# Layer 0's front: one root chain for 16 tiles, and a softmax subtraction behind the mask

## The diff under test

The first half's four groups are added first, and one chain works out the roots of all 16 tiles; it raises `x_scaled` by two, so both pairs of groups are released by it. In `choose`, the subtraction that the softmax's exponentials need comes behind the mask for the first half (`part` 0), of both layers; for the second half it stays where it was.

```diff
-                def x_scales(pair):
-                    t0, t1 = 2 * pair * TPG, 2 * (pair + 1) * TPG
+                def x_scales(pair, pairs=1):
+                    t0, t1 = 2 * pair * TPG, 2 * (pair + pairs) * TPG
...
                     nc.vector.scalar_tensor_tensor(shift_x[:, t0:t1], mean[:, t0:t1], -1.0, rstd[:, t0:t1], ALU.mult,
-                                                   ALU.mult).then_inc(x_scaled, 1)
+                                                   ALU.mult).then_inc(x_scaled, pairs)
...
                     first = B[:, :, 0:1].broadcast_to([P, PT, E])
-                    nc.vector.tensor_tensor(g, L[:, :, 0:E], first, ALU.subtract).then_inc(shifted, 1)
+                    if part:
+                        nc.vector.tensor_tensor(g, L[:, :, 0:E], first, ALU.subtract).then_inc(shifted, 1)
...
                     dve.sem_inc(mask_ready, 1)
+                    if not part:
+                        nc.vector.tensor_tensor(g, L[:, :, 0:E], first, ALU.subtract).then_inc(shifted, 1)
...
                 if gated:
-                    together(adds(0, 1))
-                    together(x_scales(0), adds(2, 3))
-                    together(x_scales(1), adds(4, 5))
+                    together(adds(0, 1, 2, 3))
+                    together(x_scales(0, 2), adds(4, 5))
                     together(x_scales(2))
```

## The program it belongs to

```python
x = x + _layernorm(_L0_attn_ref(_layernorm(x, axis=-1), ...), axis=-1)
x = x + _layernorm(_L0_ffn_ref(_layernorm(x, axis=-1), ...), axis=-1)

def _L0_ffn_ref(x, router_w, router_bias, gate_w, up_w, down_w, sgate_w, sup_w, sdown_w):
    ...
    logits = flat.astype(jnp.float32) @ router_w.T + router_bias
    scores = jax.nn.softmax(logits, axis=-1)
    topk_scores, topk_idx = jax.lax.top_k(scores, TOPK)
    topk_scores = topk_scores / jnp.clip(topk_scores.sum(axis=-1, keepdims=True), 1e-12, None)
    ...
    out = (sel * topk_scores.astype(flat.dtype)[:, :, None]).sum(axis=1)
    out = out + jax.nn.silu(flat @ sgate_w.T) * (flat @ sup_w.T) @ sdown_w.T
```

## Baseline

| | before |
|---|---|
| median of 3 runs | 1235.91 us (1235.47 to 1236.03) |
| profiled execution, its own time | 1231.35 us |
| profiled execution, span | 1229.0 us |
| mean granted TensorE clock | 0.842 |
| TensorE busy | 883.6 us (72%) |
| VectorE busy | 754.1 us (61%) |
| ScalarE busy | 657.7 us (54%) |
| GpSimd busy | 512.4 us (42%) |

### Its profile

The page is one execution under the profiler, slowest core; times in us unless marked ns, Lnnn a source line. Parts: engine busy times, 40 slices in busy tenths (PEclk is TensorE's granted clock), DMA queues, the critical chain, the costliest instruction groups (busy, mean ns, idle before and its releaser), DMA issues. The chain is left out here.

```text
span 1229.0 us, 19811 instructions
## 1 busy us (share of the span) xinstructions
PE 883.6 (72%) x5650; PEld 684.0 (56%) x5652; DVE 754.1 (61%) x2375; ACT 657.7 (54%) x1352; POOL 512.4 (42%) x634
## 2 busy tenths in 40 slices
PE   3796666664439999929981466777569999999910
PEld 2633455553328889929970233444458977777710
DVE  5489699998765655102675799999877410016336
ACT  4355777774833236616651577776765555555500
POOL 0003555554146666643775774000005662046055
PEclk9998777776559999969995778798868999999965
DMA  7950000000501136436751111000040222223032
GB/s 211 289 163 0 1 0 0 0 0 19 226 28 45 45 119 197 144 103 186 200 157 50 47 45 29 1 1 0 1 155 33 78 92 77 60 82 91 27 94 60
DMA packets 133844, 96.99 MB, mean 79 GB/s; under 512 B 11649, under 2 KB 125697, under 8 KB 132737
## 3 DMA queue, kind: packets, MB, share of 16 engines
q1 hardware_dynamic: 121472, 70.79, 19.3%
q0 software_dynamic: 12288, 25.19, 7.0%
HBM read 45.61 MB, written 50.33 MB: 78 GB/s over the span
## 5 line engine op out<-in xcount | busy, mean ns | idle before, releaser
L1110 POOL DMA_INDIRECT e_xs<-h_tok,rows_of x128 | 128.8, 1006 | 101.8 <-DVEq L1582 35.4
L739 ACT ACTIVATE mask<-ps_q,k_neg 128x256 bf16<-128x256 f32 x256 | 100.8, 488 | 35.8 <-PE ps_q L853 35.8
L1123 POOL DMA_INDIRECT e_got<-e_ys,e_rows_of x64 | 65.6, 1026 | 127.1 <-DMA e_ys<-e_y_rows 108.2
L1740 DVE TENSOR_TENSOR e_hidden<-e_ps_gu,e_hidden 128x512 f32<-128x512 f32 x48 | 33.2, 691 | 112.0 <-ACT e_hidden L1440 111.8
L1749 DVE COPY e_y_rows<-e_ps_y 128x512 f32<-128x512 f32 x20 | 13.8, 692 | 138.0 <-PE e_ps_y L1307 138.0
L853 PE MATMUL ps_q<-q_parts,pick 128*128 (+1 forms) x256 | 59.4, 367 | 48.8 <-DVE mask L651 41.6
L1445 ACT ACTIVATE e_hidden<-e_ps_up 128x512 f32<-128x512 f32 x80 | 47.8, 597 | 84.1 <-PE e_ps_up L1289 84.1
L1259 PE MATMUL e_ps_gu<-e_w_all,e_x_turned 128*128 x384 | 91.1, 380 | 0.4 <-ACT e_x_turned L1434 0.4
L1110 POOL DMA_INDIRECT e_xs<-h_tok,e_rows_of x64 | 65.5, 1023 | 50.5 <-DVEq L1582 17.1
L1307 PE MATMUL e_ps_y<-e_w_all,e_h_turned 128*128 x640 | 84.2, 275 | 0.0
L2235 POOL DMA_INDIRECT c_got<-e_ys,rows_of x64 | 71.2, 1113 | 29.9 <-issue 19.2
(11 more groups left out here) (402 smaller groups left out, 2539.1 us busy)
## 6 DMA issues: line engine op xcount, KB each, us to landing
e_x_rows<-e_xs SPq DMA_DIRECT2D x68, 256.0 KB, 2.9
e_ys<-e_y_rows SPq DMA_DIRECT2D x68, 256.0 KB, 2.5
e_xs<-zeros SPq DMA_DIRECT2D x2, 6144.0 KB, 34.2
e_w_all<-in_w SPq DMA_DIRECT2D x4, 1536.0 KB, 13.4
e_xs<-zeros SPq DMA_DIRECT2D x2, 2560.0 KB, 27.8
e_w_all<-in_w SPq DMA_DIRECT2D x4, 1024.0 KB, 10.9
x_tok<-in_x SPq DMA_DIRECT2D x4, 512.0 KB, 6.0
e_xs<-h_tok,rows_of POOLq DMA_INDIRECT x128, 2.3
```

The source lines that it names most:

```text
L739: last = nc.scalar.activation(mask[u][QS // 2 + j][keys][:, h * T:(h + 1) * T], psq[1][:, h * T:(h + 1) * T], ACT.Sign, bias=k_neg[u][:, k ...
L1110: nc.gpsimd.indirect_dma_start(out=xs[part], out_offset=bass.IndirectOffsetOnAxis(ap=rows_of[:, t * K + k:t * K + k + 1], axis=0), in_=til ...
L1123: nc.gpsimd.indirect_dma_start(out=got[t % GB][:, k * P:(k + 1) * P], out_offset=None, in_=ys[part], in_offset=bass.IndirectOffsetOnAxis(a ...
L1740: nc.vector.tensor_tensor(hidden[n % HB][:, :].rearrange("p (t c) -> p t c", c=P), ps_gu[n % 2][:, :].rearrange("p (t c) -> p t c", c=2 * ...
```

## Measured

Run time stayed within half a per cent, up by 0.15%.

The kernel with the change takes 1236.29 us, median of 24 runs (1234.48 to 1238.57); the kernel before takes 1234.30 us, median of 24 runs (1231.64 to 1238.14). The ratio is 1.0015 with a 95% interval of 1.0007 to 1.0022: 0.9 to 2.7 us slower.

A forecast was written before the change was run, and what follows sets the result against it. The prediction took layer 0's front to be bound by a serial chain across engines, not throughput. Later logits (+1.6 us) less the moved subtraction (0.6) gave +1.0 us: 1236.9 us, 1235.0 to 1239.2 in 8 cases of 10.

The forecast's parts named there:

- A microsecond lost ahead of the placing of the rows reaches the end in full: Layer 0's front: a serial chain up to placing the first half's row numbers, so any delay there reaches the total undiminished.
- The merge releases groups 2 and 3 earlier, and ScalarE can't use it: Layer 0's front: groups 2 and 3 released about 2 us earlier, but ScalarE first needs two groups and an evacuation.
- The single chain ends 2.7 us later: 3.1 for two more groups of additions, less 0.4 for waits within the chain: VectorE's root chain, layer 0's front: end moves from 317.43 to about 320.1, releasing groups 0 and 1 2.7 us later.
- Group 2 starts 1.6 us later, and the logits with it: ScalarE in layer 0's front: group 2 starts at 323.9 in place of 322.34; logits come about 1.6 us later.
- The subtraction gives back 0.6 us in layer 0 and nothing in layer 1: VectorE behind the mask: about 0.6 of the subtraction's 0.69 us falls into the 1.33 us wait for counts; layer 1 nothing.
- The slower way, a later rise of TensorE's clock in the shared experts' stage: Shared stage: five microseconds more at the lower clock cost about 2.5 us, giving 1239.4 us; slower by over 0.2%: chance 0.12.

## Review

### Why the prediction was right, and which term was too small

The forecast was +1.0 us, within 0.2%; measured were +1.9 us (0.9 to 2.7). The direction and the mechanism held. That the forecast of 1236.9 us lies only 0.6 us from the measured 1236.29 is in part luck: it was built on a median of 1235.91 us of three runs of the kernel before, and that of 24 runs was 1234.30.

The main cause of the outcome: the merged root chain releases the first groups later, and that lies on one serial line of work which ends with GpSimd's first scatter, the first copy of tokens to their experts' rows. Counted from the front's beginning (the second small fill of layer 0's `routed`) the release, the chain's last step, comes 3.36 us later, the logits 2.48 us later, and the moved subtraction returns 0.59, which leaves the first scatter 1.89 us later. That agrees with the measured time. With the merge alone the first scatter came 2.55 us later; with the subtraction alone it came 0.59 us earlier and the kernel took 0.1 to 3.5 us less than before.

- *A microsecond lost ahead of the placing of the rows reaches the end in full*: right in the main. With only the release delayed, by 14.65 us (60 small memory fills on VectorE ahead of the old chain), the scatter and the second half's first expert tiles came 14.64 and 14.20 us later, and the kernel took 15.1 to 19.3 us more. To a microsecond it isn't shown: between the first scatter and those tiles the traces stray by -0.8 us (the whole change, 1.89 and then 1.08 later) to +1.2 (the whole change with GpSimd's work moved, 0.96 and then 2.18).
- *The merge releases groups 2 and 3 earlier, and ScalarE can't use it*: right. Their release came 1.51 us earlier (about 2 were forecast), ScalarE ran from group 0 to group 2 without a wait, and group 2 started 2.06 us later than before.
- *The single chain ends 2.7 us later: 3.1 for two more groups of additions, less 0.4 for waits within the chain*: mis-sized, it was 3.36. The chain started 3.86 us later and was 0.50 shorter, so the first term was too small. The old chain's first step took 0.90 us where its like take 0.16 to 0.18, and that wait was expected not to come again. It came again, on another instruction: the addition of group 2 took 1.54 us in place of 0.68. Both times GpSimd was splitting the shared experts' weights into a high and a low part. With that splitting moved behind the chains, the addition took 0.69 us, the chain started 2.93 us later than before and was again 0.50 shorter, and the first scatter was 0.96 us later than before, the +1.0 of the forecast. With the 60 fills ahead of the old chain, which put its first step behind the splitting, that step took 0.17 us.
- *Group 2 starts 1.6 us later, and the logits with it*: the first half of this follows from the release and was 2.06. Between group 2 and the logits another 0.4 us went: TensorE's turn (transpose) of group 2 now stands behind the logits of group 0, which it used to be past while it waited, and comes 2.48 us later.
- *The subtraction gives back 0.6 us in layer 0 and nothing in layer 1*: right, 0.59 us and 0.01 us.
- *The slower way, a later rise of TensorE's clock in the shared experts' stage*: it came later, and the loss was small. The stage's products became fast 3.57 us later from the front's beginning, where the first of them came 2.40 us later, and the stage's first 18 products took 0.49 us more. But TensorE then waits for the second half's scattered rows, which came 1.08 us later, and that wait only shrank from 22.04 to 20.04 us: the clock's loss there was absorbed in it.

What stays open: with the merge alone the interval of the time (-0.6 to +2.2 us) lies under the 2.55 us that its scatter lost, though the test with the long delay showed no part of that size absorbed. Beside the same runs of the kernel before, the median with the subtraction alone lies 1.3 us lower than its scatter says (1.86 us faster for 0.59), and the median without the additions between the chain's steps 0.2 us higher (0.56 us slower for 0.36). So a median of 12 runs strays from what the scatter says by more than a microsecond, and why isn't shown. And one profiled execution can't be read for the total. Layer 1's attention, which the change doesn't touch, took 241.82 us in the trace of before and 243.40 in that of after; in the experiments' traces it took 241.95 to 245.92, and 244.46 with the subtraction alone, where the front was faster. Why it varies wasn't tried.

### What to carry to other kernels

Merging two latency-bound chains saves instructions (19 on VectorE here, 2.9 us of its busy time) and costs latency where the first chain's result was what the next engine waited for: ask when the first consumer is released, not how much work is left. On such a line even an instruction moved from ahead of a hand-over into the wait behind it is worth nearly its length, 0.59 us for one of 0.69. And a step that is much longer than its equals in a trace (0.90 beside 0.16) can be a collision with another engine, as it was here: it then belonged to the moment and not to the instruction, and hit what stood there after the change.

### What the runs showed of the hardware

An addition on VectorE with both operands in the on-chip memory is held up by a GpSimd operation that reads from it. GpSimd's timeline after the change, where these operations split the shared experts' weights:

```profile
311.80 1.66 POOL L1101 TENSOR_TENSOR e_sgate_lo<-e_x_rows,e_sgate_hi 128x512 fp32r<-128x512 f32 x1
313.40 1.07 POOL L1099 CAST e_sup_hi<-e_x_rows 128x512 fp32r<-128x512 f32 x1
314.55 1.27 POOL L1101 TENSOR_TENSOR e_sup_lo<-e_x_rows,e_sup_hi 128x512 fp32r<-128x512 f32 x1
```

VectorE's addition of group 2 stood from 314.83 to 316.37, 0.55 us past the end of GpSimd's last one (315.82), so most of its own 0.68 us ran only then. GpSimd pays as well: its first subtraction took 1.66 us and its second conversion 1.07, and with VectorE idle, in the run with the splitting moved behind the chains, they took these:

```profile
325.60 1.28 POOL L1103 TENSOR_TENSOR e_sgate_lo<-e_x_rows,e_sgate_hi 128x512 fp32r<-128x512 f32 x1
326.81 0.62 POOL L1101 CAST e_sup_hi<-e_x_rows 128x512 fp32r<-128x512 f32 x1
```

Before the change it was the old chain's first step, an operation of 0.16 to 0.18 us elsewhere, that took 0.90 us, from 311.74 to 312.64, beside this one, which ended at 312.61:

```profile
311.35 1.26 POOL L1101 TENSOR_TENSOR e_sup_lo<-e_x_rows,e_sup_hi 128x512 fp32r<-128x512 f32 x1
```

The Trainium skill, "SBUF — State Buffer", section "Who interferes with whom", states that a VectorE instruction with two SBUF inputs contends with a GpSimd instruction that reads SBUF, its second input coming through the read interface that they share. The trace agrees: 1.54 us beside GpSimd's subtraction, 0.69 us without it.
